# Loading the first expert tile after twelve token tiles have been scattered instead of eight

### Which function is being tuned?

```python
x = x + tanh(g_xattn) * attention(layernorm(x), ctx, mask)     # 16 heads, softmax over 77 rows
h = layernorm(x)
logits = h @ gate_w.T
top_v, top_i = top_k(logits, 2)
probs = softmax(top_v)
for e in range(8):                                             # w[e] is 0 for tokens that did not choose e
    y += w[e] * (silu(h @ wg[e].T) * (h @ wu[e].T)) @ wd[e].T
x = x + tanh(g_ffn) * y
```

### What does the change do?

SyncE waits for the scatters of groups 0 to 1 (tiles 0 to 7) and of group 2 (tiles 8 to 11) instead of the first two groups alone. VectorE computes the flag `need_i` after it has read the ranks of the last group, so that `rank[0, 0, 0]` counts the rows of expert 0 in tiles 0 to 11 instead of 0 to 7. The second possible value, "wait for all scatters", stays.

```diff
-            sp.wait_ge(rows_sent[0], SENT[0])
+            for n in range(2):
+                sp.wait_ge(rows_sent[n], SENT[n])
             sp.wait_ge(rows_there, 1)
             sp.wait_ge(rows_there, sp.value_load(need_i[0:1, 0:1], min_val=1, max_val=2))
...
-            step(dve.tensor_scalar(need[:, :], rank[:, 0, 0:1], float(TR), -1.0, ALU.is_ge, ALU.mult))
-            settle()
-            dve.tensor_scalar(need_i[:, :], need[:, :], 2.0, None, ALU.add).then_inc(rows_there, 1)
             residual(NT - 1, 1)
             take_logits(NG - 1)
             choose(NG - 1)
             read_ranks(NG - 1)
+            dve.wait_ge(rank_read, NG)
+            step(dve.tensor_scalar(need[:, :], rank[:, 0, 0:1], float(TR), -1.0, ALU.is_ge, ALU.mult))
+            settle()
+            dve.tensor_scalar(need_i[:, :], need[:, :], 2.0, None, ALU.add).then_inc(rows_there, 1)
             dve.wait_ge(rank_ps, NG + 1)
             place_rows(NG - 1)
```

### What does the profiler show before the change?

One profiled execution on the slowest core, in us unless ns is written; L12 is line 12 of the kernel. 1 busy time (PEld: TensorE's weight loads), 2 busy tenths in 40 slices (PEclk: granted clock), 3 DMA queues, 4 the chain that ended last, 5 costly groups with the idle time before them and its releaser, 6 DMA issues.

```text
span 548.5 us, 10825 instructions
## 1 busy us (share of the span) xinstructions
PE 480.8 (88%) x3439; PEld 447.3 (82%) x3440; DVE 326.4 (59%) x813; ACT 264.1 (48%) x583; POOL 209.2 (38%) x207
## 2 busy tenths in 40 slices
PE   1898988899996029999999999999999999999970
PEld 0466877678785029999999999999999999999970
DVE  4794776877766316647647548548548548454440
ACT  3535854556655016437437437447447346343430
POOL 6486665558775722030330330331231231232033
PEclk9999999999999558999999999999999999999995
DMA  8930000017103327623623623523523520220121
GB/s 272 352 92 0 1 1 1 2 59 289 39 30 128 110 71 223 230 22 101 191 23 100 194 23 108 180 29 104 181 39 116 160 44 3 39 44 6 34 23 15
DMA packets 18977, 50.45 MB, mean 92 GB/s; under 512 B 3520, under 2 KB 11584, under 8 KB 15616
## 3 DMA queue, kind: packets, MB, share of 16 engines
q1 hardware_dynamic: 8288, 19.87, 10.9%
q10 hardware_dynamic: 3168, 19.82, 10.6%
q0 software_dynamic: 7488, 10.35, 9.9%
HBM read 33.94 MB, written 16.62 MB: 92 GB/s over the span
## 4 chain that ended last, share of the span: by engine, by line
PE 72%; POOL 9%; DVE 7%; issue 7%; DMA 2%; ACT 2%; DVEq 0%; POOLq 0%; ACTq 0%; SPq 0%
PE ps L1064 38%; PE ps L1074 18%; PE ps L951 4%; POOL xs L485 3%; PE ps L919 2%; PE ps L1087 2%; POOL rstd L494 2%; PE ps L1052 2%; PE ps L871 1%; PE ps L935 1%; POOL p_sb L471 1%; PE ps L830 1%; POOL x_all L517 1%; PE ps L890 1%; DMA x_all<-in_x 1%
## 5 line engine op out<-in xcount | busy, mean ns | idle before, releaser
L1064 PE MATMUL ps<-xt,w_hi 128*128 128x288 f32 x1024 | 200.2, 300 | 0.5 <-DVE xt L1414 0.5
L569 POOL DMA_INDIRECT out<-y,idx x48 | 74.9, 1560 | 247.2 <-DVE y L1466 239.3
L1064 PEld LDWEIGHTS ps<-xt,w_hi 128*128 128x128 f32 x1024 | 157.4, 191 | 0.8 <-issue 0.8
L1074 PE MATMUL ps<-ht,w_hi 128*128 128x288 f32 x512 | 120.1, 295 | 0.8 <-DVE ht L1452 0.8
L1064 PE MATMUL ps<-xt,w_lo 128*128 128x288 f32 x512 | 110.5, 297 | 0.0
L1447 DVE TENSOR_TENSOR hid<-sg,ps 128x288 f32<-128x288 f32 x128 | 57.9, 452 | 71.1 <-ACT sg L743 70.8
L743 ACT ACTIVATE sg<-ps 128x288 f32<-128x288 f32 x128 | 52.8, 412 | 94.4 <-PE ps L1064 94.3
L1074 PEld LDWEIGHTS ps<-ht,w_hi 128*128 128x128 f32 x512 | 88.5, 188 | 1.0 <-DVE ht L1452 1.0
L1064 PEld LDWEIGHTS ps<-xt,w_lo 128*128 128x128 f32 x512 | 83.0, 191 | 0.0
L1452 DVE TENSOR_TENSOR ht<-hid,ht 128x288 fp32r<-128x288 f32 x128 | 58.4, 456 | 39.0 <-ACT ht L747 36.9
L747 ACT CAST ht<-hid 128x288 fp32r<-128x288 f32 x128 | 55.5, 434 | 41.9 <-DVE hid L1447 41.9
(11 more groups left out here) (154 smaller groups left out, 606.8 us busy)
## 6 DMA issues: line engine op xcount, KB each, us to landing
w_raw<-in_wg_t ACTq DMA_DIRECT2D x6, 1024.0 KB, 4.8
w_raw<-in_wu_t ACTq DMA_DIRECT2D x6, 1024.0 KB, 4.9
w_raw<-in_wd_t ACTq DMA_DIRECT2D x6, 1024.0 KB, 5.0
xs_t<-xs SPq DMA_DIRECT2D x17, 297.0 KB, 3.0
xs<-pad_rows SPq DMA_DIRECT2D x12, 297.0 KB, 8.4
x_all<-in_x SPq DMA_DIRECT2D x4, 512.0 KB, 6.9
w_raw<-in_wg_t SPq DMA_DIRECT2D x2, 1024.0 KB, 6.5
w_raw<-in_wu_t SPq DMA_DIRECT2D x2, 1024.0 KB, 8.9
```

The costliest lines, as they stand in the source:

```text
L569: pool.indirect_dma_start(out_rows, bass.IndirectOffsetOnAxis(ap=idx[0:TC, c:c + 1], axis=0), y[0:TC, c, :], None, bounds_check=NTOK - 1, ...
L1064: mm = pe.matmul(ps[2 * (i % 2) + m][:, 0:TR], lhsT=w[:, m, k * FI + i * P:k * FI + (i + 1) * P], rhs=xt[:, part, k, :], start=(k == 0 and ...
L1074: mm = pe.matmul(ps[4 + c][:, 0:TR], lhsT=w[:, 2, j * D + c * P:j * D + (c + 1) * P], rhs=ht[:, part, j, :], start=(j == 0 and part == 0 a ...
```

### How fast was the old version?

| what | value |
|---|---|
| time, median of 3 runs | 550.04 us (547.04 to 550.37) |
| the profiled execution's own time / span | 550.13 / 548.5 us |
| PE (TensorE matmul) busy | 480.8 us, 88% |
| DVE (VectorE) busy | 326.4 us, 59% |
| POOL (GpSimd) busy | 209.2 us, 38% |
| mean granted TensorE clock | 0.956 |

### What happened to the run time?

The edit saved 1.6% of the run time.

The kernel took 541.26 us (median; 538.40 to 541.72) against 550.20 us before: a ratio of 0.984, 95% interval 0.981 to 0.987, 8.9 us less. The profiled execution's own time is 541.51 us, its span 539.9 us. Single executions of each kernel here lie 2.6 to 3.5 us apart; those of the kernel before and of the change lie mostly near the upper end.

What follows compares the result with a forecast made beforehand. The prediction took a chain across engines, not TensorE, as the bound: scatters, then the first expert tile's load. Moving that load and everything behind it 10.1 us earlier, with nothing for the clock, gave 540.0 us, range 537.3 to 543.0.

Steps and rivals of the forecast that it cites:

- the shift carries to the end: TensorE, full behind the gap, passes its earlier start on to the end; second tile's load wanted only some 18 us later.
- twelve tiles hold 288 rows: Condition for the early load: tiles 0 to 11 hold some 345 of expert 0's about 460 rows, over 288.
- the size of the shift: First expert tile's load moves from 198.98 to about 188.9, and everything behind it by 10.1 us.
- the flag would be ready and the slots not late: Flag stands by about 182.8; place_rows ends some 0.4 us later, still before GpSimd comes to tile 12 at 187.5.
- the clock adds nothing: Clock at 0.50 in TensorE's gap, expected the same at the restart, only earlier; counted as nothing.

### Why was the prediction right, and where its sum missed?

**The main cause.** The gain is the earlier load of the first expert tile: it was issued at 190.26 instead of 198.98 us, 8.7 us earlier, and the profiled span is 8.6 us shorter. With the flag's new steps kept but its answer forced to "wait for all scatters" the kernel took 549.83 us, ratio 0.9993 to the kernel before; with the new wait alone and the flag in its old place 549.37 us, ratio 0.9984; with both 541.26 us, ratio 0.984. So neither part brings the gain alone, to within the intervals of 0.2 to 0.3%. TensorE's idle time ahead of the first tile fell from 19.64 to 9.97 us.

**That the shift carries to the end** was right. From the load's issue to the span's end it is 349.5 us before and 349.6 us after, and 348.1 to 349.6 us in the profiles of all six kernels (these two and four variants of them), while the issue moves over 12.7 us. TensorE is full behind the restart, and the second tile's load, which still waits for all scatters, costs nothing: after the change its transposes start at 212.91 straight behind a product, with no wait, 19.6 us after the restart where the prediction had some 18.

**That twelve tiles hold 288 rows** was right: the load went out at 190.26, with six scatters still to be issued. The count of about 345 rows, estimated from the bytes moved in the expert stage, was not measured.

**The step that failed is the size of the shift.** The prediction had the load issued at about 188.9, 10.1 us earlier, as soon as the scatters of tiles 8 to 11 are in. It was issued at 190.26, 8.7 us earlier. Of the missing 1.36 us, 0.93 is the time from the last of these scatters' landing to the load's issue. The sum took about 0.25 us for it, which is what the chain of waits of the kernel before shows:

```profile
198.76 0.02 POOLq L558
...
198.83 0.05 POOLq L559
...
198.90 0.02 SPq L359
```

There the last scatter landed at 198.74, GpSimd's sequencer passed it on, SyncE woke at 198.90 and issued at 198.98: 0.24 us. In that kernel SyncE had loaded the flag into its register at 175.1, long before, and stood in the last wait (durations in ns, then the start in us):

```profile
L358 SPq TENSOR_LOAD <-need_i x1: 655/655/655, 175.1 to 175.1; - x1
```

After the change the scatters land last and the flag is loaded behind them:

```profile
L359 SPq TENSOR_LOAD <-need_i x1: 684/684/684, 189.2 to 189.2; - x1
```

This is 0.68 us for the register load, with 0.18 us more on the same line, 1.18 us in all from landing to issue. The prediction carried a delay over from a place where its expensive part had been hidden. With the flag loaded ahead of the scatters' wait the delay is 0.10 us and the median time 539.34 us against 541.26, so the step is shown by its removal in the trace; in the times it is within their spread. The Trainium skill, page "DMA: Bandwidth & Descriptors", section "Latency and other measured facts", gives a floor of about 600 ns for loading a register from memory (`tensor_load`). The flag's load took 0.61 to 0.70 us in five of the six kernels here, but 0.48 us in the variant that loads it ahead of the scatters' wait, and later loads by SyncE in the changed kernel took 0.26 us, so the floor does not hold here:

```profile
L375 SPq TENSOR_LOAD <-base_i x7: 262/263/281, 220.2 to 462.7; - x7
```

What makes the flag's load longer than these was not tried.

The other 0.43 us is the last scatter of tile 11, which was issued 0.41 us later and took 2.45 instead of 2.43 us to land. This profile was already behind long before the code that changed: the first product of the first attention tile with the values starts at 50.47 instead of 49.86. Behind the issue another 0.1 us went to the load itself, which took 3.04 instead of 2.90 us.

**That the flag would be ready and the slots not late** was right, with other sizes. The flag was written at 183.71, 5.4 us ahead of the scatters' landing. The steps put between the ranks and the slots (the row numbers that the scatters read) delayed the slots by 0.2 us, not 0.4: from the ranks' read to the start of the last slot step it is 1.64 us (183.29 to 184.93) against 1.43 (182.22 to 183.65). The first scatter that reads these slots, tile 12's first, came 2.8 us after they stood, in GpSimd's usual rhythm of 1.26 us:

```profile
184.93 0.16 DVE L1345 CAST slot<-slot_f 128x8 int32<-128x8 f32 x1
...
187.90 0.96 POOL L486 DMA_INDIRECT xs<-big,slot  x1 [0.30 <-issue]
```

The timeline after the change names the slots as the releaser of the scatter at 185.37. That one is tile 11's first, which the program issues ahead of its wait for these slots; GpSimd's sequencer passed that wait at 185.13, two scatters ahead of the engine, and the scatter at 185.37 kept the same 0.30 us of idle time as the others. How late the slots could have come without holding up tile 12 was not tried.

**That the clock adds nothing** was nearly right: it stood at 0.50 in both gaps, and after the first product stayed there for 5.8 us against 6.1 before, worth some 0.15 us. That the two profiles agree so closely is luck: in the four variants the same time was 2.8 to 4.0 us.

### What carries over to other kernels?

Where a flag that is read at run time guards a transfer and stands before the long wait ends, load it into the register ahead of that wait, not behind it: the load alone took 0.48 to 0.70 us here, hidden in one order and on the critical path in the other. Before a delay is carried over from a profile, look at whether the engine was already standing in its last wait when the event came. And when the engine behind a gap is full to the end, compare "from the transfer's issue to the end of the span" across kernels: it separates the change's gain from what differs between executions.

### What did the runs show that was not expected?

The clock's return after the gap varies between kernels that restart TensorE at the same place: 6.1 us after the first product in the kernel before, 3.4 us in the change with its flag forced to "wait for all scatters", and 2.8 us in the kernel before with the new wait alone, all three with a load at about 199 us. At half speed that makes up to some 1.65 us of difference, an estimate. The Trainium skill, page "TensorE: Matmul & The Clock Gate", section "Part 1: The HAM clock gate", says that the default state is the throttled one, that activity releases it, and that the point of the change differs from run to run with where in the chip's own rhythm the first products fall. The rows agree that the low level stands in the gap and ends only behind products; that the moment differs between executions of one kernel, and for this reason, no run here shows, since each kernel has one profile.

A second place where the clock differs lies far ahead of the change. In the profile of the variant that loads its flag ahead of the scatters' wait the clock stayed at 1.00 from 80 to 100 us, where it was 0.91 in the change and in the other four kernels:

```profile
80.00:100.00 20.00, 16.37 (x113) 13.89 (x113) 16.17 (x29) 11.03 (x25) 12.41 (x9) 1.00 0.00 1
```

The same stretch of the changed kernel:

```profile
80.00:100.00 20.00, 16.73 (x100) 14.25 (x100) 14.57 (x27) 9.56 (x22) 12.07 (x9) 0.91 0.00 1
```

TensorE ran 113 products there instead of 100. This variant was 0.66 us ahead of the change at GpSimd's step at 82 us (81.75 against 82.41), 2.33 us at its next one (91.12 against 93.45), and 2.40 us at tile 11's last scatter, so most of its lead was gained where the clock of the change dipped, to 0.50 from 82 to 84 us. That such a dip makes up much of the 3 us between the fast and the usual executions of each kernel fits, but rests on one profile and was not tried. The mean clocks of the single executions point that way in part: the fastest of the change (538.40 us) had 0.969 and the others 0.964 to 0.967, but in this variant the highest clock, 0.968, belongs to the middle one of five (539.34 us).
